# Seven block products for eight in the score and value products of a fused attention and feed-forward layer

## What was changed

The score operand and the value product of each sub are formed as two groups each, so four groups G in a sub, and a group has seven block products for eight: the normed rows (now float16, one buffer for two) and the weights are cut into blocks, sums of the blocks are formed ahead (`xsum` for the rows, `weight_sum` once for the weights), and the running sums are copied out of PSUM by ScalarE (`near`) and added up by VectorE (`far`). In the score operand a matmul streams 256 columns, in the value product 512. Sums of the next norm, the added residual and the unit work are spread over the groups; no unit work stands in the first group but the first rounding. Signs of the units come from ScalarE. Buffers are laid out anew: two staging buffers for three, one buffer of ternary weights for two, and `xmo` in the place of the row buffer, so that the next rows are loaded when the old ones are stored. The first block's sums over features of the second half are formed by eight matmuls each on TensorE, and its norm steps are in the last sub; in the second product of the later blocks some fold and norm steps are later by a few instructions.

```diff
+        xs = at("xs", [128, 4, 4, HALF], F16, XS * KB)
+        xn = at("xn", [128, DC, SUB], F16, XN * KB)
...
+        def quad(G, which):
+            s = G % 4
+            t = 0 if which in ("11", "12") else 1
+            d = 0 if which in ("11", "21") else 1
+            if s < 2:
+                return qs[:, 4 * d + 2 * s:4 * d + 2 * s + 2, t * HALF:(t + 1) * HALF]
+            return vs[:, 2 * t + s - 2, d * SUB:(d + 1) * SUB]
...
-            for nm, dst, src in (("wv", wvs, wv_t), ("wg", wgs, wg_t), ("wo", wos, wo_t)):
+            for blk in range(4):
+                e.dma_start(wv7[:, blk, :, :], bass.AP(wv_t, blk * 128 * 4 * BL,
+                            [[4 * BL, 128], [BL, 4], [1, BL]])).then_inc(s_w["wv"], 16)
+            for nm, dst, src in (("wg", wgs, wg_t), ("wo", wos, wo_t)):
                 e.dma_start(dst[:], bass.AP(src, 0, [[D, 128], [128 * D, DC], [1, D]])).then_inc(s_w[nm], 16)
...
+                if j == 0:
+                    for bank, src in ((psm, xb[t]), (stsq, fsq)):
+                        for d in range(DC):
+                            mm = e.matmul(bank[:], oneM[:], src[:, d, :], start=(d == 0), stop=(d == DC - 1))
+                        mm.then_inc(s_fst, 1)
+                else:
+                    e.matmul(fc[:], oneM[:], ffold[0][:], start=True, stop=True).then_inc(s_fst, 1)
+                    e.matmul(fb[:], oneM[:], ffold[1][:], start=True, stop=True).then_inc(s_fst, 1)
...
+            def hm(P, G):
+                i, s = divmod(G, 4)
+                bank = {2: pb[2], 3: pb[3], 5: pb[3]}.get(P, pb[G % 2])
+                if s == 0:
...
+                if P == 1:
+                    if s >= 2:
+                        e.wait_ge(s_b21, G - 1)
+                    elif i >= 1:
+                        e.wait_ge(s_res, 8 * i - 3 + 3 * s)
+                elif P == 2:
+                    if s >= 1:
+                        e.wait_ge(s_b11, G)
+                    elif i >= 1:
+                        e.wait_ge(s_res, 8 * i - 2)
+                elif P == 5:
+                    if s >= 1:
+                        e.wait_ge(s_b12, G)
+                    elif i >= 1:
+                        e.wait_ge(s_res, 8 * i - 1)
+                elif P == 6:
+                    e.wait_ge(s_n1, G + 1)
+                elif P == 3:
+                    e.wait_ge(s_n5, G + 1)
+                elif P == 7:
+                    e.wait_ge(s_nU, G + 1)
+                else:
+                    e.wait_ge(s_b22, G + 1)
...
+                first = P in (1, 2, 5)
+                if s < 2:
+                    for j in (0, 1):
+                        for kc in range(4):
+                            mm = e.matmul(bank[:, j * HALF:(j + 1) * HALF],
+                                          wa7[:, OP[P], kc, (2 * s + j) * 128:(2 * s + j + 1) * 128], xq(P, kc, 0, HALF),
+                                          start=(first and j == 0 and kc == 0), stop=(kc == 3), skip_group_check=True)
+                else:
+                    for kc in range(4):
+                        mm = e.matmul(bank[:], xq(P, kc, (s - 2) * 128, 128), wv7[:, OP[P], kc, :],
+                                      start=(first and kc == 0), stop=(kc == 3), skip_group_check=True)
+                mm.then_inc(s_m[P], 1)
+
...
             for i in range(nsub):
-                xn = xns[i % 2]
-                e.wait_ge(s_xn, i + 1)
-                for do in range(DC):
-                    if do >= 4:
-                        e.wait_ge(s_pe, 8 * i + do - 3)
-                    elif i >= 1:
-                        e.wait_ge(s_res, 8 * i - 3 + do)
-                    for kc in range(DC):
-                        mm = e.matmul(pb[do % 4][:], wa[:, kc, do * 128:(do + 1) * 128], xn[:, kc, :],
-                                      start=(kc == 0), stop=(kc == DC - 1))
-                    mm.then_inc(s_p, 1)
-                if i == 0:
-                    e.wait_ge(s_w["wv"], 16)
-                for do in range(DC):
-                    if do >= 4:
-                        e.wait_ge(s_ve, 8 * i + do - 3)
-                    else:
-                        e.wait_ge(s_pe, 8 * i + do + 5)
-                    for kc in range(DC):
-                        mm = e.matmul(pb[do % 4][:], xn[:, kc, (do // 2) * 128:(do // 2 + 1) * 128],
-                                      wvs[:, kc, (do % 2) * 512:(do % 2 + 1) * 512],
-                                      start=(kc == 0), stop=(kc == DC - 1))
-                    mm.then_inc(s_v, 1)
-                if i == nsub - 2:
-                    fstats(0, 0)
-                e.wait_ge(s_pe, 8 * (i + 1))
-                if i >= 1:
-                    e.wait_ge(s_go, 8 * i)
+                for s in range(4):
+                    G = 4 * i + s
+                    hm(1, G)
+                    if s:
+                        hm(7, G - 1)
+                    hm(5, G)
+                    hm(2, G)
+                    if s:
+                        hm(4, G - 1)
+                    hm(6, G)
+                    hm(3, G)
+                    if i == nsub - 1 and s == 0:
+                        fstats(0, 0)
+                hm(7, G)
...
+            def sign_unit(u):
+                k = NUNIT + u
+                e.wait_ge(s_rnd, u + 1)
+                if u >= 1:
+                    e.wait_ge(s_wst, 16 * u)
+                e.activation(wt[:, 0:4 * BL], stg[k % 2][:], AF.Sign, bias=nrcol[:], scale=1.0).then_inc(s_t0, 1)
...
+            def near(G, which):
+                if which == "21":
+                    e.wait_ge(s_m[4], G + 1)
+                    e.copy(quad(G, "21"), like(G, pb[G % 2])).then_inc(s_b21, 1)
+                    return
+                P, s_free, bank, dst, s_done = {"1": (1, s_b11, pb[G % 2], t11, s_n1), "5": (5, s_b22, pb[3], t22, s_n5),
+                                                "U": (6, s_b12, pb[G % 2], t12, s_nU)}[which]
+                e.wait_ge(s_m[P], G + 1)
+                if G >= 1:
+                    e.wait_ge(s_free, G)
+                e.copy(dst[:], bank[:]).then_inc(s_done, 1)
...
+                for s in range(4):
+                    G = 4 * i + s
+                    near(G, "1")
+                    if s >= 1 and len(aq) > s - 1:
+                        abs_sum(aq[s - 1])
+                    if s == 0 and tq and tq[0] == 0:
+                        round_unit(0)
+                    if s == 1 and len(tq) > 0:
+                        sign_unit(tq[0])
+                    if s == 2 and len(tq) > 1:
+                        round_unit(tq[1])
+                    if s == 3 and len(tq) > 1:
+                        sign_unit(tq[1])
+                    if last2 and s == 3:
+                        fsquares(0, 0, (0,))
+                    if last and s == 1:
+                        means(0, 0)
+                    if last and s == 2:
+                        rows_ln(0, 0)
+                    if last and s == 3:
+                        fsquares(0, 1, (0,))
+                    near(G, "5")
+                    if s >= 1:
+                        near(G - 1, "21")
+                    near(G, "U")
+                    if last and s == 2:
+                        rows_exp(0, 0)
+                    if s in (1, 2) and i + 1 < nsub:
+                        squares1(i + 1, (s - 1,))
+                near(G, "21")
+                if last:
+                    fsquares(0, 1, (1,))
                 for do in range(DC):
-                    e.wait_ge(s_p, 8 * i + do + 1)
-                    e.copy(qs[:, do, :], pb[do % 4][:]).then_inc(s_pe, 1)
-                    if do == 1 and len(tq) > 0:
...
+            def xsum(j, k):
...
+                    e.wait_ge(s_xs, 4 * j + k)
+                in0, in1, op = ((A21, A22, ALU.add), (xs[:, 0, :, :], A11, ALU.subtract),
+                                (A12, xs[:, 1, :, :], ALU.subtract), (A11, A21, ALU.subtract))[k]
+                e.tensor_tensor(xs[:, k, :, :], in0, in1, op).then_inc(s_xs, 1)
+
...
+            def xadd(j, c):
+                e.wait_ge(s_xn, j + 1)
+                e.tensor_tensor(xf[j % 2][:, 2 * c:2 * c + 2, :], xf[j % 2][:, 2 * c:2 * c + 2, :],
+                                xn[:, 2 * c:2 * c + 2, :], ALU.add).then_inc(s_xadd, 1)
+
+            def far(G, which):
+                P, s_copy, bank, t, s_done = {"11": (2, s_n1, pb[2], t11, s_b11), "12": (3, s_nU, pb[3], t12, s_b12),
+                                              "22": (7, s_n5, pb[G % 2], t22, s_b22)}[which]
+                e.wait_ge(s_m[P], G + 1)
+                e.wait_ge(s_copy, G + 1)
+                e.tensor_tensor(quad(G, which), like(G, bank), like(G, t), ALU.add).then_inc(s_done, 1)
+
+            def weight_sum(w, P, sl, s_T):
+                b11, b21, b22, b12, t1, t2, t3 = (w[:, k, sl, :] for k in range(7))
+                dst, in0, in1 = {5: (t1, b12, b11), 7: (t3, b22, b12), 6: (t2, b22, t1), 4: (b12, b21, t2)}[P]
```

(179 more changed lines are left out.)

510 lines of the change are left out of this document (250 added, 260 removed).

## The program it belongs to

```python
# chunked linear attention, chunks of 32 rows, x is [32, 2048, 1024]
Q, K, V = x @ W_q.T, x @ W_k.T, x @ W_v.T
S = einsum('bncd,bnkd->bnck', Qc, Kc) * mask      # mask: decay ** (row - column), lower triangle
O = einsum('bnck,bnkd->bncd', S, Vc)
out = sigmoid(x @ W_g.T) * O @ W_o.T + x
# feed-forward, ternary weights, FF = 4096
h = gelu(x @ ternary(W1).T + b1)
out = h @ ternary(W2).T + b2
```

## Baseline

| what | value |
|---|---|
| time, median of 3 runs | 2617.82 us (2616.95 to 2618.06) |
| the profiled execution's own time | 2617.63 us |
| its span, slowest core | 2616.0 us (all cores 2611.7 to 2616.0) |
| TensorE busy | 2552.3 us, 98% |
| VectorE busy | 1662.1 us, 64% |
| ScalarE busy | 1259.1 us, 48% |
| TensorE's share of the chain of waits | 90% |
| stretch 200 to 1150 us (first half): TensorE, VectorE, ScalarE busy | 941.66, 634.03, 473.99 us |
| stretch 1250 to 2616 us (second half): the same | 1343.96, 872.35, 656.20 us |
| granted TensorE clock from 60 us on | 1.00 |

### Profiler output for the unedited kernel

One profiled execution on the slowest core, in us unless ns is written; L12 is line 12 of the kernel. 1 busy time (PEld: TensorE's weight loads), 2 busy tenths in 40 slices (PEclk: granted clock), 3 DMA queues, 4 the chain that ended last, 5 costly groups with the idle time before them and its releaser, 6 DMA issues.

```text
span 2616.0 us, 41242 instructions; the slowest of 8 cores (2611.7 to 2616.0 us)
## 1 busy us (share of the span) xinstructions
PE 2552.3 (98%) x12486; PEld 1170.8 (45%) x12486; DVE 1662.1 (64%) x2284; ACT 1259.1 (48%) x1811; POOL 81.6 (3%) x123
## 2 busy tenths in 40 slices
PE   5999999999999999999999999999999999999998
PEld 2444444444444444444444444444444444444443
DVE  2555456777777775657657657657667667657544
ACT  2355554544445443553553653653653653653542
POOL 1000000000000000000000000000000000000000
PEclk8999999999999999999999999999999999999999
DMA  9555544554555413224324324324423423423322
GB/s 181 132 188 178 172 150 127 160 145 141 144 157 163 135 45 102 93 92 141 115 98 136 121 94 139 124 93 133 129 93 126 137 90 120 146 86 121 117 86 93
DMA packets 108420, 329.96 MB, mean 126 GB/s; under 512 B 8626, under 2 KB 25266, under 8 KB 100018
## 3 DMA queue, kind: packets, MB, share of 16 engines
q1 hardware_dynamic: 80706, 235.06, 28.3%
q0 software_dynamic: 27504, 92.28, 12.8%
HBM read 272.78 MB, written 65.01 MB: 129 GB/s over the span
## 4 chain that ended last, share of the span: by engine, by line
PE 90%; issue 3%; DVE 2%; ACT 2%; DMA 1%; DVEq 0%; POOL 0%; ACTq 0%; POOLq 0%
PE pb L594 25%; PE pv L563 12%; PE pb L521 8%; PE pb L458 8%; PE pb L493 8%; PE psm L563 8%; PE stsq L563 8%; PE pb L469 8%; DMA prep<-wk_n 1%; PE pv L508 1%; PE pv L480 1%; PE pb L424 1%; DVE acc L1219 1%; ACT t L845 0%; DVE xop L1037 0%
## 5 line engine op out<-in xcount | busy, mean ns | idle before, releaser
L594 PE MATMUL pb<-hop,wur 128*128 128x512 bf16 x3584 | 790.4, 379 | 16.3 <-DVE acc L1219 16.3
L594 PEld LDWEIGHTS pb<-hop,wur 128*128 128x128 fp8e4 x3584 | 349.9, 98 | 444.0 <-issue 29.6
L563 PE MATMUL pv<-xop,wur 128*128 128x512 f16 x1536 | 386.2, 379 | 1.1 <-DVE t L1158 0.2
L563 PE MATMUL psm<-xop,wur 128*128 128x512 f16 x1024 | 262.6, 379 | 1.3 <-ACT t L873 1.1
L563 PE MATMUL stsq<-xop,wur 128*128 128x512 f16 x1024 | 262.8, 379 | 0.0
L493 PE MATMUL pb<-xns,wgs 128*128 128x512 bf16 x1024 | 240.9, 381 | 0.0
L563 PEld LDWEIGHTS pv<-xop,wur 128*128 128x128 fp8e4 x1536 | 146.2, 97 | 189.1 <-issue 21.1
L458 PE MATMUL pb<-xns,wa 128*128 128x512 bf16 x1024 | 225.3, 381 | 1.8 <-ACT wa L733 0.9
L521 PE MATMUL pb<-qs,wos 128*128 128x512 bf16 x1024 | 226.4, 379 | 0.2 <-DVE qs L1115 0.2
L469 PE MATMUL pb<-wvs,xns 128*128 128x512 bf16 x1024 | 223.6, 379 | 0.0
L1181 DVE TENSOR_TENSOR hop<-hop,h 128x512 bf16<-128x512 bf16 x128 | 54.4, 425 | 220.4 <-ACT h L816 220.4
(11 more groups left out here) (126 smaller groups left out, 2905.8 us busy)
## 6 DMA issues: line engine op xcount, KB each, us to landing
wur<-wq SPq DMA_DIRECT2D x256, 448.0 KB, 3.6
stg<-wu_t SPq DMA_DIRECT2D x64, 1024.0 KB, 5.5
xf<-x_t SPq DMA_DIRECT2D x64, 512.0 KB, 4.4
out_t<-acc POOLq DMA_DIRECT2D x31, 1024.0 KB, 6.7
xmid<-xmo SPq DMA_DIRECT2D x16, 1024.0 KB, 10.0
xr<-xmid POOLq DMA_DIRECT2D x32, 512.0 KB, 6.2
wq<-wt POOLq DMA_DIRECT2D x32, 448.0 KB, 5.6
xb<-xmid POOLq DMA_DIRECT2D x7, 2048.0 KB, 21.1
```

Of the source, the lines that this page charges most:

```text
L563: mm = e.matmul(bank[:], w[:, OP[P], kc, :], xop[:, OP[P], kc, :], start=(P in (1, 2, 5) and kc == 0), stop=(kc == 3), skip_group_check=True)
L594: mm = e.matmul(bank[:], wur[unit_2(q, k // 4) % RING][:, OP[P], k % 4, :], hop[:, k, OP[P], :], start=(P in (1, 2, 5) and k == 0), stop=( ...
```

## A guess before measuring

The prediction took TensorE to bound the kernel wherever the change acts, and summed -55 (fewer products) + 4 (waits) + 7 (start) + 6 (sums) + 2 (turn) - 8 (norm steps) = -44, so 2574 us, range 2558 to 2598.

## On the chip

Slower: a run takes 2.1% more time than it did.

The changed kernel is slower: 2671.13 us median of three runs (2666.30 to 2676.25), and 2713.51 us in a fourth, against 2617.48 us; the ratio is 1.0206, 95% interval 1.0189 to 1.0224. The profiled execution took 2666.30 us, its slowest core spans 2664.7 us (all cores 2648.7 to 2664.7). The forecast was 2574 us. In some executions, of the kernel before too, cores of one die run at a lower granted clock than the others for a stretch (near 0.8 in the traces): the 2713.51 us is of that kind and stands in no ratio, and of a trace with such a stretch only the other cores are read.

The account below looks back on a forecast made before the run.

Parts of the forecast that it names:

- Seven products for eight save 3.45 us a sub: Score operand and value product: 56 of 64 matmuls left in each, 1.73 us less per product, 55 us over 16 subs.
- Small waits at the turn of a sub, 4 us in all: First half: VectorE's added additions and row sums, some 11 us a sub, mostly fit, costing 4 us in all.
- A stall of 7 us at the start: Behind the first group: the value weights' four sums, 1.2 us each, stand ahead of VectorE's first additions, costing 7 us.
- 28 more matmuls, 6 us, and 2 us at the turn to the second half: Second half's first block: its sums take 28 more matmuls of 216 ns, 6 us; the turn there some 2 us.
- The later norm steps give back 8 of 16.3 us: TensorE's 16.3 us wait for VectorE's accumulation: later norm steps should take back 8 us of it.
- The strongest way to slower: VectorE falls behind in ternary subs; each of 64 groups waits 1 us or more, about 2630 us; chance of slower 0.04.

## Looking back

### Why the prediction was wrong

The main cause: with the changed buffers two steps of ScalarE wait for transfers, and as they stand in front of the copies out of PSUM in its fixed order, TensorE stops in nearly every sub (512 rows of the first half). On the slowest core the 15 subs between the first and last scores product took 949.10 us with the change. With the residual kept apart from the row buffer, the row loads early, and the sums of a sub's last ternary unit earlier (a unit is a 448 KB piece of the ternary weights, four are stored in a sub), ScalarE's waits for the rows and for the unit store fell there from 76 to 12 us, the 15 subs took 886.24 us, and the kernel went from 2666 us and above to 2599 to 2605 us, 0.56% faster than before. Of these 62.9 us, 41.0 are idle time of TensorE (length less busy time, 71.7 against 30.7) and 21.8 are longer busy time (877.37 against 855.58).

- **Seven products for eight save 3.45 us a sub: right.** A sub of 59.42 us takes 56.3 us where nothing waits, so 3.1 us come back of 3.45. The 256-column matmuls go at 0.87 us for eight, 109 ns apiece, in proportion to the 128-column ones. The Trainium skill, "TensorE: Matmul & The Clock Gate" (section "Wait — 56ns, not 53.3ns?"), puts the start-to-start time at columns over 2.4 GHz plus 2.5 ns; the trace agrees, 109 ns at 256 columns.
- **Small waits at the turn of a sub, 4 us in all: this step failed.** The sum took what is added to be VectorE's, looked at its busy time, and gave the smaller buffers no term. VectorE's own part was too small too: with the waits for transfers cut, TensorE still waits 1.4 us for it at the turn of each of the eight ternary subs, some 11 us. But the loss comes from the transfers. The change put the residual into the row buffer, so a row load could start only behind the last of four stores: the load's time from issue to landing went from 4.4 to 8.4 us in the median, and it began behind a store of 2 to 6 us. The change also left one buffer of ternary weights for two and moved the sign to ScalarE, so the first sign of a sub waited for the store of the unit before, which was issued beside the four row loads and landed after 8.5 to 11.1 us. That store was no faster before, 8.5 to 15.3 us beside the row loads, but with two buffers nothing waited for it. The first square and the first sign both stand in the second group of a sub. By the prediction's terms the 15 subs were to shrink by some 45 us (15 times 3.45, less 4 of waits and 3 of the added sums); they grew by 45.4.
- **What the wait itself costs was not the whole price.** After 5.47 us without work eight matmuls take 1.86 us for 1.04, at a granted clock of 0.50, so they run at 1.2 GHz and not 2.4, and the granted clock of whole subs with long waits is 0.92 to 0.97, against 1.00 in every sub before but two. The matmuls are the same in number, so this is the 21.8 us of longer busy time above. The Trainium skill, "TensorE: Matmul & The Clock Gate" (section "HAM oscillation — how this bites in real kernels"), warns that waits for DMA between bursts of matmuls send the array back to its lower clock; the trace agrees, 1.86 us for 1.04 after the wait.
- **A stall of 7 us at the start: right in size.** From the last copy of the formed weights to the first scores product the chain took 28.46 us before and 31.17 us after; with 3.45 us saved and one product of 0.87 us moved behind the scores it should have been 24.1 us, so 7 us were lost, 5.05 of them in one wait for VectorE. In front of that wait VectorE had not only the value weights' four sums, 4.7 us, but also two additions to the row buffer, 2.4 us, which the prediction did not name.
- **28 more matmuls, 6 us, and 2 us at the turn to the second half: too small.** Half of these matmuls, some 3 us, lie in the last of the 15 subs. The rest of the last sub took 41.1 us for 31.4. Of these 9.7 us, 3.5 are matmuls of the sums and 0.9 a product that now stands behind the scores; 3.4 us are two waits for VectorE, whose norm steps of the first block stand between the gate's multiplications; what is left, some 2 us, goes with a granted clock of 0.96 in this stretch.
- **The later norm steps give back 8 of 16.3 us: too cautious.** The wait fell to 1.2 us, 3.9 us of new waits stand in front of the later blocks' sums over features, and the second half is 10.95 us shorter in all. This is read from the traces; no run put the norm steps back.
- **The strongest way to slower named the wrong engine.** It had VectorE fall behind in all 64 groups, for about 2630 us. The loss is larger, 2671 us, and it comes in one or two places of a sub, from ScalarE's waits for transfers.

In the ternary subs the store's wait hid the rows' wait. With the residual apart and the row loads early alone, the subs without ternary work fell to 56 to 61 us, the ternary ones stayed at 65, and the cores read spanned at most 2642 us, so about half of the loss came back. With the last unit's sums earlier alone, the ternary subs fell to 58 to 60 us on four of eight cores, while the slowest core waited 62 us for its rows and the time stayed at 2673 us. With the shared buffer kept and each row load issued behind the store of the next quarter, both waits shrank and six cores spanned at most 2622 us. With the shared buffer kept, those sums earlier and ScalarE's squares one group later, ScalarE waited for no rows on any core, though the rows were loaded as in the change. So it is the place of the waiting step that costs, not the late rows in themselves. Then the loads into the staging buffers, two for three, became the next wait, 6.6 and 7.0 us in two subs on one core, and the kernel took 2636 to 2650 us.

What remains of the distance from 2599 to 2605 us to the forecast 2574 us lies mostly in the same 15 subs, 886 us where the prediction's terms give some 859. TensorE is idle for 30.7 us there: some 11 us behind VectorE at the turns of subs, and some 16 behind ScalarE, which still waits for rows and staging loads. This was read from the trace; no run took these waits out.

### What to carry to other kernels

When a change buys TensorE time with on-chip memory, list every buffer that it merges or drops, and ask for each which transfer must now end before the next may start, and which engine's program stands behind that transfer. An engine that is half idle can still stop the kernel, if one of its steps waits for a transfer in front of the copies that free PSUM; put such steps as late as their results allow. And where two waits stand close together, taking out one can show nothing in the time (2673 us with the unit store's wait gone, on a kernel of 2666 to 2676): look at the waits and at single stages, and take out both.

### What the runs showed of the hardware

- A transfer's time depends on what is issued beside it: on the slowest core with the change the 448 KB unit store landed after 3.9 to 6.5 us (median 4.6) in the 24 places without row loads beside it, and after 8.5 to 11.1 us (median 10.2) in the 8 places with four 512 KB row loads. With the row loads spread between the residual's stores, ScalarE's wait for that store fell from 43 to 50 us to 23 to 29 us, by core. The Trainium skill, "DMA: Bandwidth & Descriptors" (section "Issuing engines are not separate DMA queues"), says that transfers started by different engines run on the same 16 DMA engines and interleave; the trace agrees, for the store is issued by GpSimd and the loads by the sync engine, and the store took 10.2 us beside them for 4.6 without.
- The cores of one run can differ widely where waits for transfers set the time: in the run with only the last unit's sums earlier the wait for the rows was 19 us on one core and 62 us on another, and the spans ran from 2606 to 2671 us, where the kernel before spreads over 4 us. The time is the slowest core's: six cores of that run are 20 to 53 us shorter than with the change, and the time shows nothing of it. Why two cores got their rows so much later stays open.
